# Summing the squares of a LayerNorm: eight chunks through TensorE, or two chunks that VectorE has added up, in two parts of a 24-tile feed-forward pipeline

## The chip, the cores and the metric

The kernel runs on the 8 cores of one Trainium2 chip. Every core runs the same program on a sequence of its own. The metric is the device time of the slowest core, in microseconds (us). Each core has a TensorE (PE, matmuls), a VectorE (DVE), a ScalarE (ACT), a GpSimd (POOL) and a SyncE (SP, which starts most DMAs here).

## The reference

One "macaron" layer over x of shape 8 x 2048 x 1024: half a feed-forward network, a state-space mixer, half the same feed-forward network again. Cut to what matters here:

```
x = x + 0.5 * ffn(layernorm(x), ...)
x = x + attn(layernorm(x), ...)
x = x + 0.5 * ffn(layernorm(x), ...)

def ffn(h):
    for blk in range(3):
        y = h @ W[2*blk].T + bias + lora
        y = layernorm(y)
        y = gelu(y)
        h = (y @ W[2*blk+1].T + bias + lora) + h
    return h
```

The feed-forward weights W arrive as 4-bit integers with scales. A layernorm needs, for each token, the mean and the mean of the squares over the 1024 features. Both are sums over features, and the features lie across partitions.

## The kernel before, in words

A core holds one sequence, 2048 tokens, as `hb`: features on partitions in 8 chunks of 128, tokens along the free dimension, bf16. Tokens are cut in 4 tiles of 512. The feed-forward network is called twice (call 0 before the mixer, call 1 behind it). One call is 3 blocks x 4 token tiles = 12 tiles, n = 0 to 11; N = 12*call + n numbers them over both calls. A tile has two linears, phase (1,n) and phase (2,n), each of 8 output chunks (`och`) of 8 matmuls 128x512. The phases follow each other as (1,0), (1,1), (2,0), (1,2), (2,1), and so on (`PHASES`), so (1,n+1) stands between (1,n) and (2,n).

Every engine has its instructions in an order written out by hand, and runs them strictly in that order; semaphores tie the engines together. The output chunks go through three PSUM banks in turn: before its fourth chunk from now TensorE waits until the bank is read (`pe_bank_free`). In phase (1,n) ScalarE reads the bank out to `ybuf` (`act_ev`, L1380); in phase (2,n) VectorE reads it and adds it to `hb` (`dve_res`, L964).

The norm between the two linears. VectorE squares the 8 chunks of a tile in two instructions of 128x2048 (`dve_sq`, L916, into `sqb`), at the end of its part of phase (1,N). TensorE then sums them over features with matmuls by a matrix of ones, 8 of them of 128x512 (`pe_stat`, L452), in phase (2,n) for the tile N = n+1, behind `och` 1 in call 0 and behind `och` 2 in call 1. ScalarE makes the inverse root (`act_r`, L1385, L1390), VectorE scales `ybuf` with it (`dve_norm`, L954, placed behind `dve_res` of `och` 4), and ScalarE applies the gelu (L1397). In call 1 (N >= 12) VectorE adds each half of the squares to itself twice, 128x1024 and 128x512 (L922, L925), so that 512 columns are left of 2048, and TensorE needs 2 matmuls (L445).

In call 0, phases (1,0) to (1,9), the weights are dequantized beside all this, four rows k a phase: VectorE multiplies (L856), TensorE makes the low-rank part (`pe_deq`, L431, behind `och` 1, 3, 5 and 7), and VectorE adds the two (`dve_deq_add`, L879 or L883). The fourth add of a phase waits for the matmuls behind `och` 7 and stands in VectorE's order directly ahead of the squares:

```
                for i in range(4):
...
                        dve_deq_add(e, k0 + i)
...
                dve_sq(e, N, 0)
                dve_sq(e, N, 1)
```

GpSimd waits for each of these adds and issues DMAs (the weight's copy to memory, L1693, and casts of other weights, L1697 and L1699). Behind the last one it multiplies the mixer's output weights, a 128x2048 tensor at a time (`pool_wout`, L1671). In phase (2,8) VectorE prepares constants for that between the squares and its first `dve_res`: `dve_mprep` (L995, L997) and `dve_wprep` (L890 to L896).

The norm of a call's input (numbered L: 0 to 3 call 0, 4 to 7 the mixer, 8 to 11 call 1; `pe_ln`, `act_ln_sq`, `dve_ln_mid`, `dve_ln_apply`). Its statistics are two sums: of the tile (8 matmuls, L411) and of its squares (8 matmuls, L417). For L = 10 and 11, which TensorE makes inside phases (1,0) and (1,1) of call 1 behind `och` 4, `dve_ln_pairs` adds both down first (L937 to L949, eight instructions a tile), and TensorE needs 2 + 2 matmuls (L401, L406). Behind them come the mean (L818), the variance (L822), and the two passes over the tile (L832, L839).

Of the kernel before, what the change touches and what calls it, by code (L numbers as in the profile page):

```python
# [12 lines left out]
OP = AluOpType  # L13
# [22 lines left out]
        "wof0", "wof1", "wof2", "wof3", "wocc", "wosc", "womm", "wocen", "wost0", "wost1", "oscl",  # L36
        "asp0", "asp1", "yq", "hs", "lq", "cvmm", "xbs", "cdl0", "cdl1", "cdl2", "wo2", "wo3", "wo4")


def build_program():  # L40
# [95 lines left out]
    qf = qi[:].bitcast(F32)  # L136
    hsum = la_sb[:]

# [33 lines left out]
    def bank(i):  # L172
        return ps[:, i * 512:(i + 1) * 512]
# [216 lines left out]
    def pe_ln(e, L):  # L390
        t = L % 4
        ln_in(e, L, 1)
        if L == 8:
            e.wait_ge(s["expe"], 128)
            e.wait_ge(s["ya"], 64)
        if L:
            e.wait_ge(s["lvar"], L)
        if L >= 10:
            for h in range(2):
                e.wait_ge(s["hs"], 4 * (L - 10) + 2 * h + 2)  # L400
                mm = e.matmul(out=bank(5), lhsT=onesb_sb[:], rhs=hsum[:, h * 1024:h * 1024 + 512],  # L401
                              start=h == 0, stop=h == 1)
            mm.then_inc(s["lsum"], 1)
            for h in range(2):
                e.wait_ge(s["lq"], 4 * (L - 10) + 2 * h + 2)
                mm = e.matmul(out=bank(6), lhsT=onesb_sb[:], rhs=lsq[:, h * 2048:h * 2048 + 512],  # L406
                              start=h == 0, stop=h == 1)
            mm.then_inc(s["lsqm"], 1)
            return
        for dc in range(8):  # L410
            mm = e.matmul(out=bank(5), lhsT=onesb_sb[:], rhs=hchunk(dc, t),  # L411
                          start=dc == 0, stop=dc == 7)
        mm.then_inc(s["lsum"], 1)
        for dc in range(8):
            if dc % 4 == 0:
                e.wait_ge(s["xsq"], 2 * L + 1 + dc // 4)
            mm = e.matmul(out=bank(6), lhsT=onesb_sb[:], rhs=lsq[:, dc * 512:(dc + 1) * 512],  # L417
                          start=dc == 0, stop=dc == 7)
        mm.then_inc(s["lsqm"], 1)

    def pe_deq(e, k):
# [13 lines left out]
        mm.then_inc(s["lomm"], 1)  # L435

    def pe_stat(e, N):
        if N:
            e.wait_ge(s["yln"], N)
        else:  # L440
            e.wait_ge(s["bmean"], 3)
        if N >= 12:
            for h in range(2):
                e.wait_ge(s["yq"], 4 * (N - 12) + 2 * h + 2)
                mm = e.matmul(out=bank(7), lhsT=onesb_sb[:], rhs=sqb[:, h * 2048:h * 2048 + 512],  # L445
                              start=h == 0, stop=h == 1)
            mm.then_inc(s["ystat"], 1)
            return
# [28 lines left out]
    def pe_linear(e, call, which, n):  # L477
# [11 lines left out]
        for och in range(8):  # L489
# [18 lines left out]
            if och == 1 and (which, n) == (1, 1):  # L508
                pe_stat(e, call * 12)
            if och == 1 + call and which == 2 and n < 11:  # L510
                pe_stat(e, N + 1)
# [400 lines left out]
    def dve_sq(e, N, h):  # L912
        e.wait_ge(s["yev"], N * 8 + 4 * h + 4)
        if N:
            e.wait_ge(s["ystat"], N)
        e.tensor_tensor(out=sqb[:, h * 2048:(h + 1) * 2048], in0=yhalf(N, h), in1=yhalf(N, h),  # L916
                        op=OP.mult).then_inc(s["ysq"], 1)
        if N >= 12:
            q = sqb[:, h * 2048:(h + 1) * 2048]
            k = 4 * (N - 12) + 2 * h  # L920
            e.wait_ge(s["ysq"], 2 * N + h + 1)
            e.tensor_tensor(out=q[:, 0:1024], in0=q[:, 0:1024], in1=q[:, 1024:2048],  # L922
                            op=OP.add).then_inc(s["yq"], 1)
            e.wait_ge(s["yq"], k + 1)
            e.tensor_tensor(out=q[:, 0:512], in0=q[:, 0:512], in1=q[:, 512:1024],  # L925
                            op=OP.add).then_inc(s["yq"], 1)

    def dve_ln_pairs(e, L):

        for h in range(2):  # L930
            k = 4 * (L - 10) + 2 * h
            ln_in(e, L, h)
            if L > 10:
                e.wait_ge(s["lsum"], L)
            x = hsum[:, h * 1024:(h + 1) * 1024]
            xs = htile(L % 4, h)
            e.tensor_tensor(out=x.rearrange("p (c t) -> p c t", c=2), in0=xs[:, 0:2, :],  # L937
                            in1=xs[:, 2:4, :], op=OP.add).then_inc(s["hs"], 1)
            e.wait_ge(s["hs"], k + 1)
            e.tensor_tensor(out=x[:, 0:512], in0=x[:, 0:512], in1=x[:, 512:1024],  # L940
                            op=OP.add).then_inc(s["hs"], 1)
        for h in range(2):
            k = 4 * (L - 10) + 2 * h
            q = lsq[:, h * 2048:(h + 1) * 2048]
            e.wait_ge(s["xsq"], 2 * L + h + 1)
            e.tensor_tensor(out=q[:, 0:1024], in0=q[:, 0:1024], in1=q[:, 1024:2048],
                            op=OP.add).then_inc(s["lq"], 1)
            e.wait_ge(s["lq"], k + 1)
            e.tensor_tensor(out=q[:, 0:512], in0=q[:, 0:512], in1=q[:, 512:1024],  # L949
                            op=OP.add).then_inc(s["lq"], 1)  # L950

# [90 lines left out]
    def dve_ffn(e, call):  # L1042
# [16 lines left out]
        for which, n in PHASES:  # L1059
            N = call * 12 + n  # L1060
            if which == 1:
                k0 = 8 + 4 * n
                if n >= 10:
                    dve_hook(e, call, n - 10)
                    if call == 0:
                        dve_wout(e, (1, 4)[n - 10])
                if n < 2 and call == 1:
                    dve_ln_pairs(e, 10 + n)
                for i in range(4):
# [1116 lines left out]
```

## Time and profile before

| | us |
|---|---|
| median of 3 runs | 1566.21 |
| lowest, highest | 1560.85, 1567.87 |
| the profiled execution, its own time | 1552.96 |
| span of its slowest core (core 3) | 1551.1 |
| spans of the other cores | 1546.6 to 1550.1 |
| granted TensorE clock, mean | 0.966 to 0.970 |

| engine, core 3 | busy us | share of the span |
|---|---|---|
| PE | 1402.9 | 90% |
| DVE | 959.8 | 62% |
| ACT | 812.6 | 52% |
| POOL | 422.9 | 27% |

Call 0 takes about the first 512 us of the span, the mixer goes to about 1190 us, and call 1 is the rest. A line of the timeline gives start, duration, engine, line of the kernel, operation, output and inputs, and how many instructions are merged; in brackets stands how long the engine was idle before and what released it. The duration of a merged line runs to the modelled end of its last instruction, so the next line may start before it ends. The granted clock is a share of full speed: 1.00 is 2.4 GHz and 0.50 is 1.2 GHz.

### The profile page before, as it was taken

To read this page: it belongs to the slowest core of one execution; us is meant where nothing else is said; L and a number is where in the kernel's file an instruction comes from. 1 tells how busy PE (TensorE), PEld (TensorE's weight loads), DVE (VectorE), ACT (ScalarE), POOL (GpSimd) and SP (SyncE) were. 2 spreads that over 40 slices of the span, in tenths; PEclk is the share of its full clock that TensorE was granted. 3 is DMA by queue.
4 is the path that set the end of the run, shared out by engine and by line. 5 is a ranking of instruction groups with operands and counts; after the bars stand their busy time and mean duration, and the time that the engine had idled before them with its cause. 6 is when DMAs were issued, how large, how long until landed. Compare 5 with 4: busy or idle time off the path is not lost.

```text
span 1551.1 us, 24909 instructions; the slowest of 8 cores (1546.6 to 1551.1 us)
## 1 busy us (share of the span) xinstructions
PE 1402.9 (90%) x7267; PEld 629.6 (41%) x7267; DVE 959.8 (62%) x1230; ACT 812.6 (52%) x1164; POOL 422.9 (27%) x563
## 2 busy tenths in 40 slices
PE   2588899999888786999999999999889899999997
PEld 0233344443444333444444444444334344444443
DVE  4766656666796556568536863786567654534556
ACT  3355445544554556577437743764453664554552
POOL 0011111211222364536724672355343000000000
PEclk9799999999999988899999999999999999999999
DMA  9766486578743635333553454345705201400055
GB/s 266 230 147 170 99 172 134 146 193 212 235 163 104 182 112 137 89 100 105 150 163 100 111 156 158 103 119 163 224 20 183 78 0 55 136 1 1 1 167 186
DMA packets 89896, 204.45 MB, mean 132 GB/s; under 512 B 12404, under 2 KB 21912, under 8 KB 87800
## 3 DMA queue, kind: packets, MB, share of 16 engines
q1 hardware_dynamic: 73976, 148.99, 33.4%
q0 software_dynamic: 14336, 52.21, 13.0%
q10 hardware_dynamic: 1456, 1.67, 0.5%
q8 instruction: 66, 1.08, 0.3%
q14 instruction: 62, 0.51, 0.1%
HBM read 171.99 MB, written 53.87 MB: 146 GB/s over the span
## 4 chain that ended last, share of the span: by engine, by line
PE 74%; DVE 8%; issue 7%; ACT 5%; DMA 3%; POOL 2%; DVEq 0%; SPq 0%; ACTq 0%; POOLq 0%
PE ps L499 36%; PE ps L573 13%; PE ps L725 7%; PE ps L584 3%; PE ps L695 2%; DMA xh<-xin 1%; PE ps L646 1%; ACT ybuf L1397 1%; PE ps L647 1%; PE ps L431 1%; PE ps L411 1%; PE ps L417 1%; PE ps L452 1%; DVE hb L839 1%; DMA wi<-winb 1%
## 5 line engine op out<-in xcount | busy, mean ns | idle before, releaser
L499 PE MATMUL ps<-hb,wbuf 128*128 128x512 bf16 x1536 | 355.6, 390 | 20.5 <-DVE hb L839 10.8
L499 PE MATMUL ps<-ybuf,wbuf 128*128 128x512 bf16 x1536 | 343.7, 381 | 11.6 <-DVE hb L964 3.5
L573 PE MATMUL ps<-hb,wi 128*128 128x512 bf16 x1120 | 266.3, 386 | 11.5 <-DMA wi<-winb 7.2
L499 PEld LDWEIGHTS ps<-hb,wbuf 128*128 128x128 bf16 x1536 | 150.0, 100 | 218.4 <-issue 54.4
L499 PEld LDWEIGHTS ps<-ybuf,wbuf 128*128 128x128 bf16 x1536 | 149.1, 98 | 198.1 <-issue 24.2
L1380 ACT ACTIVATE ybuf<-ps,bc_sb 128x512 bf16<-128x512 f32 x192 | 128.5, 682 | 170.0 <-PE ps L499 169.8
L964 DVE SCALAR_TENSOR_TENSOR hb<-ps,bc_sb,hb 128x512 bf16<-128x512 f32 x192 | 140.1, 748 | 91.9 <-PE ps L499 91.7
L573 PEld LDWEIGHTS ps<-hb,wi 128*128 128x128 bf16 x1120 | 109.1, 99 | 146.5 <-issue 26.1
L1397 ACT ACTIVATE ybuf<-ybuf,lnb_sb,lnw_sb 128x512 bf16<-128x512 bf16 x192 | 138.5, 801 | 0.3
L916 DVE TENSOR_TENSOR sqb<-ybuf 128x2048 bf16<-128x2048 bf16 x48 | 57.8, 1222 | 123.4 <-ACT ybuf L1380 123.4
L1693 POOL DMA_DIRECT2D wdq<-wbuf x48 | 27.2, 567 | 331.2 <-DVE wbuf L883 203.5
L725 PE MATMUL ps<-yb,wo 128*128 128x512 bf16 x512 | 114.9, 379 | 0.0
L1677 POOL DMA_DIRECT2D out<-xh x10 | 7.9, 790 | 367.1 <-DVE xh L972 341.5
L1508 ACT ACTIVATE zs<-ps 128x512 bf16<-128x512 f32 x64 | 37.1, 596 | 101.1 <-PE ps L573 100.9
L1790 POOL TENSOR_TENSOR zs<-yb 128x512 bf16<-128x512 bf16 x64 | 80.3, 1256 | 26.5 <-DVE yb L1221 24.4
L584 PE MATMUL ps<-pre,cd 128*128 128x512 bf16 x288 | 74.7, 386 | 12.1 <-POOL pre L1722 10.2
L1809 POOL TENSOR_TENSOR state<-state,dgt 128x512 f32<-128x512 f32 x64 | 81.5, 1305 | 11.3 <-ACT sbf L1591 10.9
L1171 DVE SCALAR_TENSOR_TENSOR xf<-th,xb 128x512 bf16<-128x512 f32 x64 | 46.9, 734 | 54.8 <-ACT xb L1501 52.5
L1491 ACT CAST pre<-ps 128x512 bf16<-128x512 f32 x72 | 42.1, 585 | 69.9 <-PE ps L573 60.2
L1722 POOL COPY pre<-hal 128x3 bf16<-128x3 bf16 x72 | 26.7, 371 | 180.9 <-ACT pre L1491 180.1
L1397 ACT ACT_TABLE_LOAD x24 | 30.8, 1283 | 85.8 <-DVE ybuf L954 85.8
L1558 ACT ACTIVATE eb<-ps 128x512 bf16<-128x512 f32 x128 | 69.9, 600 | 10.1 <-PE ps L647 9.7
(186 smaller groups left out, 1977.8 us busy)
## 6 DMA issues: line engine op xcount, KB each, us to landing
wi<-winb SPq DMA_DIRECT2D x140, 256.0 KB, 3.2
qi<-wqt SPq DMA_DIRECT2D x32, 512.0 KB, 8.7
xh<-xin SPq DMA_DIRECT2D x16, 1024.0 KB, 11.2
wo<-woutb SPq DMA_DIRECT2D x64, 256.0 KB, 3.7
wdq<-wbuf POOLq DMA_DIRECT2D x48, 256.0 KB, 6.9
wbuf<-wdq SPq DMA_DIRECT2D x48, 256.0 KB, 6.5
out<-xh POOLq DMA_DIRECT2D x10, 1024.0 KB, 6.7
cd<-cdgb SPq DMA_DIRECT2D x72, 128.0 KB, 2.1
```

The costliest lines, as they stand in the source:

```text
L499: mm = e.matmul(out=bank(G % 3), lhsT=wtile(call, w, dc)[:, och * 128:och * 128 + 128], rhs=hchunk(dc, t) if which == 1 else ychunk(n, dc) ...
L573: mm = e.matmul(out=ubank(u), lhsT=wslot(u)[:, dc * 128:(dc + 1) * 128], rhs=hchunk(dc, t), start=dc == 0, stop=dc == 7)
L584: mm = e.matmul(out=ubank(("cv", t, u)), lhsT=dslot(U)[:, i * 128:(i + 1) * 128], rhs=pslot(U)[:, 1 + i:513 + i], start=i == 0, stop=i == 3)
L725: mm = e.matmul(out=ubank(u), lhsT=wohalf(i)[:, j % 8 * 128:(j % 8 + 1) * 128], rhs=yb[:, j * 512:(j + 1) * 512], start=j == 0, stop=j == 15)
L916: e.tensor_tensor(out=sqb[:, h * 2048:(h + 1) * 2048], in0=yhalf(N, h), in1=yhalf(N, h), op=OP.mult).then_inc(s["ysq"], 1)
L964: e.scalar_tensor_tensor(out=hchunk(och, t), in0=bank(G % 3), scalar=bc_sb[:, w * 8 + och:w * 8 + och + 1], in1=hchunk(och, t), op0=OP.add ...
L1171: e.scalar_tensor_tensor(out=conv_dst(t, u), in0=half(th, U), scalar=1.0, in1=half(xb, U), op0=OP.add, op1=OP.mult).then_inc(s["csil"], 1)
L1380: e.activation(out=ychunk(n, och), in_=bank(G % 3), func=AF.Identity, bias=bc_sb[:, w * 8 + och:w * 8 + och + 1], scale=1.0).then_inc(s["y ...
L1397: e.activation(out=ychunk(n, dc), in_=ychunk(n, dc), func=AF.Gelu, bias=lnb_sb[:, c:c + 1], scale=lnw_sb[:, c:c + 1]).then_inc(s["g"], 1)
L1558: e.activation(out=eb[:, (k % 2) * 1024 + hh * 512:(k % 2) * 1024 + hh * 512 + 512], in_=bank(4 + hh), func=AF.Exp).then_inc(s["expe"], 1)
L1790: e.tensor_tensor(out=zslot(t, j), in0=y, in1=y, op=OP.mult).then_inc(s["ysqz"], 1)
L1809: e.tensor_tensor(out=st, in0=st, in1=dgt[:, d0:d0 + 8].unsqueeze(2).to_broadcast([128, 8, 64]), op=OP.mult).then_inc(s["sgm"], 1)
```

## The change

Three edits.

1. Call 0, tiles N = 3 to 9: VectorE adds the eight chunks of squares down to two, as it does in call 1, with the same two instructions per half, and TensorE sums those with 2 matmuls in place of 8.
2. For the same tiles `pe_stat` stands behind `och` 2 of phase (2,n), no longer behind `och` 1. Tiles 0, 1, 2, 10 and 11 of call 0 and all of call 1 stay as they were.
3. Call 1, input norms L = 10 and 11: `dve_ln_pairs` is gone, and TensorE makes both sums with 8 + 8 = 16 matmuls a tile, as for every other tile.

```diff
+    def qpair(N):
+
+        return N - 3 if 3 <= N < 10 else N - 5 if N >= 12 else None
+
     def pe_stat(e, N):
...
-        if N >= 12:
+        if qpair(N) is not None:
             for h in range(2):
-                e.wait_ge(s["yq"], 4 * (N - 12) + 2 * h + 2)
+                e.wait_ge(s["yq"], 4 * qpair(N) + 2 * h + 2)
                 mm = e.matmul(out=bank(7), lhsT=onesb_sb[:], rhs=sqb[:, h * 2048:h * 2048 + 512],
                               start=h == 0, stop=h == 1)
...
-            if och == 1 + call and which == 2 and n < 11:
+            if which == 2 and n < 11 and och == (1 if qpair(N + 1) is None else 2):
                 pe_stat(e, N + 1)
...
     def dve_sq(e, N, h):
...
-        if N >= 12:
+        if qpair(N) is not None:
             q = sqb[:, h * 2048:(h + 1) * 2048]
-            k = 4 * (N - 12) + 2 * h
+            k = 4 * qpair(N) + 2 * h
             e.wait_ge(s["ysq"], 2 * N + h + 1)
             e.tensor_tensor(out=q[:, 0:1024], in0=q[:, 0:1024], in1=q[:, 1024:2048],
                             op=OP.add).then_inc(s["yq"], 1)
...
     def pe_ln(e, L):
...
-        if L >= 10:
-            for h in range(2):
-                e.wait_ge(s["hs"], 4 * (L - 10) + 2 * h + 2)
-                mm = e.matmul(out=bank(5), lhsT=onesb_sb[:], rhs=hsum[:, h * 1024:h * 1024 + 512],
-                              start=h == 0, stop=h == 1)
-            mm.then_inc(s["lsum"], 1)
-            for h in range(2):
-                e.wait_ge(s["lq"], 4 * (L - 10) + 2 * h + 2)
-                mm = e.matmul(out=bank(6), lhsT=onesb_sb[:], rhs=lsq[:, h * 2048:h * 2048 + 512],
-                              start=h == 0, stop=h == 1)
-            mm.then_inc(s["lsqm"], 1)
-            return
...
-    def dve_ln_pairs(e, L):
...
-                if n < 2 and call == 1:
-                    dve_ln_pairs(e, 10 + n)
```

How this moves instructions, at three places (the orders of ScalarE, GpSimd and SyncE are unchanged). TensorE, call 0, phase (2,2), where the statistics of tile 3 are made; `ybuf` is the input of the second linear, `hb` that of the first. Before:

```order
L499 MATMUL ps<-hb,wbuf 128x512 x16
L431 MATMUL ps<-lb_sb,la_sb 128x512 x2
L499 MATMUL ps<-ybuf,wbuf 128x512 x16
L452 MATMUL ps<-sqb,onesb_sb 128x512 x8
L499 MATMUL ps<-ybuf,wbuf 128x512 x48
```

With the change:

```order
L490 MATMUL ps<-hb,wbuf 128x512 x16
L418 MATMUL ps<-lb_sb,la_sb 128x512 x2
L490 MATMUL ps<-ybuf,wbuf 128x512 x24
L436 MATMUL ps<-sqb,onesb_sb 128x512 x2
L490 MATMUL ps<-ybuf,wbuf 128x512 x40
```

Six matmuls are gone, and the two that are left stand 8 matmuls later in the phase. VectorE at the same place, from the fourth dequantizing add of phase (1,3) to the first `dve_res` of phase (2,2). With the change:

```order
L870 SCALAR_TENSOR_TENSOR wbuf<-scb,nm,ps 128x1024
L907 TENSOR_TENSOR sqb<-ybuf 128x2048
L913 TENSOR_TENSOR sqb<-sqb 128x1024
L916 TENSOR_TENSOR sqb<-sqb 128x512
L907 TENSOR_TENSOR sqb<-ybuf 128x2048
L913 TENSOR_TENSOR sqb<-sqb 128x1024
L916 TENSOR_TENSOR sqb<-sqb 128x512
L931 SCALAR_TENSOR_TENSOR hb<-ps,bc_sb,hb 128x512 x5
```

Before, the two squares stood alone between that add and the same five `dve_res`; four adds are new there. TensorE at the start of call 1, phases (1,0) and (1,1), with the change:

```order
L490 MATMUL ps<-hb,wbuf 128x512 x40
L398 MATMUL ps<-hb,onesb_sb 128x512 x8
L404 MATMUL ps<-lsq,onesb_sb 128x512 x8
L490 MATMUL ps<-hb,wbuf 128x512 x40
L436 MATMUL ps<-sqb,onesb_sb 128x512 x2
L490 MATMUL ps<-hb,wbuf 128x512 x24
L398 MATMUL ps<-hb,onesb_sb 128x512 x8
L404 MATMUL ps<-lsq,onesb_sb 128x512 x8
```

Where the x8 rows stand there were x2 before, of `la_sb` (the sums that VectorE had made) and of `lsq`.

## Rows read from the trace of the kernel before

**Rows 1.** Page, part 1: busy us, share of the span, instructions.

```profile
PE 1402.9 (90%) x7267; PEld 629.6 (41%) x7267; DVE 959.8 (62%) x1230; ACT 812.6 (52%) x1164; POOL 422.9 (27%) x563
```

**Rows 2.** Busy time of each engine from 170 to 384.04 us (call 0).

```profile
170.00:384.04 214.04, 210.59 (x937) 87.31 (x935) 129.36 (x154) 98.08 (x133) 38.01 (x72) 0.99 0.73 166
```

**Rows 3.** Timeline of TensorE, phase (2,2): start us, us, engine, line, what.

```profile
189.00 3.63 PE L499 MATMUL ps<-ybuf,wbuf 128*128 128x512 bf16 x16
192.47 1.89 PE L452 MATMUL ps<-sqb,onesb_sb 128*128 128x512 bf16 x8
194.19 10.52 PE L499 MATMUL ps<-ybuf,wbuf 128*128 128x512 bf16 x48
```

**Rows 4.** Timeline of VectorE, from the fourth dequantizing add of phase (1,3).

```profile
189.19 1.28 DVE L879 SCALAR_TENSOR_TENSOR wbuf<-scb,nm,ps 128x1024 bf16<-128x1024 f32 x1 [2.75 <-PE ps L431]
190.38 2.36 DVE L916 TENSOR_TENSOR sqb<-ybuf 128x2048 bf16<-128x2048 bf16 x2
```

**Rows 5.** Timeline of VectorE, call 1: tile 12's squares, and what follows its last add.

```profile
1209.07 1.22 DVE L916 TENSOR_TENSOR sqb<-ybuf 128x2048 bf16<-128x2048 bf16 x1
...
1214.00 0.69 DVE L937 TENSOR_TENSOR la_sb<-hb 128x1024 bf16<-128x1024 bf16 x1
```

**Rows 6.** Timeline of TensorE, call 1, phases (1,0) to (2,0).

```profile
1199.15 0.60 PE L401 MATMUL ps<-la_sb,onesb_sb 128*128 128x512 bf16 x2
...
1211.77 0.38 PE L445 MATMUL ps<-sqb,onesb_sb 128*128 128x512 bf16 x1 [2.57 <-DVE sqb L925]
1214.23 0.58 PE L445 MATMUL ps<-sqb,onesb_sb 128*128 128x512 bf16 x1 [2.09 <-DVE sqb L925]
1214.61 8.03 PE L499 MATMUL ps<-hb,wbuf 128*128 128x512 bf16 x24
...
1235.38 8.79 PE L499 MATMUL ps<-ybuf,wbuf 128*128 128x512 bf16 x40 [1.09 <-DVE hb L964]
```

**Rows 7.** Timeline of GpSimd, the first DMA behind the add of rows 4.

```profile
191.03 0.58 POOL L1693 DMA_DIRECT2D wdq<-wbuf  x1 [2.55 <-DVE wbuf L879]
```

**Rows 8.** Timeline of VectorE, call 1: an add of `dve_ln_pairs` beside GpSimd's work.

```profile
1195.31 1.32 DVE L940 TENSOR_TENSOR la_sb<-la_sb 128x512 bf16<-128x512 bf16 x1
```

**Rows 9.** Timelines of TensorE and VectorE, phase (2,4), where tile 5's statistics are made.

```profile
254.13 2.35 DVE L916 TENSOR_TENSOR sqb<-ybuf 128x2048 bf16<-128x2048 bf16 x2
254.65 3.61 PE L499 MATMUL ps<-ybuf,wbuf 128*128 128x512 bf16 x16 [1.76 <-DVE wbuf L883]
259.83 10.52 PE L499 MATMUL ps<-ybuf,wbuf 128*128 128x512 bf16 x48
```

**Rows 10.** Timelines of all engines, phase (2,8), where tile 9's statistics are made.

```profile
383.60 2.35 DVE L916 TENSOR_TENSOR sqb<-ybuf 128x2048 bf16<-128x2048 bf16 x2
384.04 3.62 PE L499 MATMUL ps<-ybuf,wbuf 128*128 128x512 bf16 x16 [1.68 <-DVE wbuf L883]
385.82 3.60 POOL L1671 TENSOR_TENSOR wbuf<-wbuf,nwc_sb 128x2048 f32<-128x2048 f32 x1 [0.53 <-ACT scb L1406]
385.87 3.58 DVE L995 TENSOR_SCALAR cbh<-cbh 128x18 f32<-128x18 f32 x1
390.95 2.07 DVE L964 SCALAR_TENSOR_TENSOR hb<-ps,bc_sb,hb 128x512 bf16<-128x512 f32 x3
391.84 2.54 PE L499 MATMUL ps<-ybuf,wbuf 128*128 128x512 bf16 x11 [0.74 <-DVE hb L964]
```

**Rows 11.** Timelines of GpSimd and VectorE, the same multiply beside a VectorE pass.

```profile
434.02 4.40 POOL L1671 TENSOR_TENSOR qi<-qi,nwc_sb 128x2048 f32<-128x2048 f32 x1 [11.28 <-ACT scb L1406]
435.53 3.97 DVE L832 TENSOR_TENSOR hb<-hb,lr_sb 128x2048 bf16<-128x2048 bf16 x1
```

**Rows 12.** Core 0's timeline of TensorE, call 1: where rows 6 have 1214.61.

```profile
1211.55 7.44 PE L499 MATMUL ps<-hb,wbuf 128*128 128x512 bf16 x24
```

**Rows 13.** Timelines of VectorE, call 1: variance of L = 10, second squares of tile 13.

```profile
1201.47 0.69 DVE L822 SCALAR_TENSOR_TENSOR v_sb<-ps,v_sb 128x512 f32<-128x512 f32 x1 [0.83 <-ACT v_sb L1364]
1229.90 1.23 DVE L916 TENSOR_TENSOR sqb<-ybuf 128x2048 bf16<-128x2048 bf16 x1 [3.97 <-ACT ybuf L1380]
```

More of the change, by code:

```diff
@@ L36 @@
         "wof0", "wof1", "wof2", "wof3", "wocc", "wosc", "womm", "wocen", "wost0", "wost1", "oscl",
-        "asp0", "asp1", "yq", "hs", "lq", "cvmm", "xbs", "cdl0", "cdl1", "cdl2", "wo2", "wo3", "wo4")
+        "asp0", "asp1", "yq", "cvmm", "xbs", "cdl0", "cdl1", "cdl2", "wo2", "wo3", "wo4")
 def build_program():
@@ L136, in build_program @@
     qf = qi[:].bitcast(F32)
-    hsum = la_sb[:]
     nwb = scb[:].bitcast(BF16)[:, 0:2 * D]
@@ L926, in dve_sq @@
                             op=OP.add).then_inc(s["yq"], 1)
-    def dve_ln_pairs(e, L):
[L930 to L950, printed above, removed]
     def dve_norm(e, N, h):
```

## The prediction

> **What bounds the kernel now.** I read the page first, for which engine could be the bound, then the windows over the part that is changed, then the timelines of TensorE and VectorE side by side where the sums stand. TensorE is busy 90% of the span, VectorE 62% [rows 1]. In the changed part of call 0 the reader should see 210.59 us of TensorE in a window of 214.04 [rows 2]: only 3.4 us are idle, so each matmul taken out is worth its full time there, as long as nothing makes TensorE wait. VectorE is busy 129 us of the same 214, so on average there is room. Whether there is room at the one place where the new adds stand, the share doesn't tell.
>
> At that place VectorE is late. Phase (2,2) starts on TensorE at 189.00 [rows 3]. VectorE waits for the low-rank matmuls behind `och` 7 of the phase before, starts the fourth dequantizing add at 189.19, and gets to the squares only at 190.38, 1.38 us into the phase [rows 4]. All of this hangs on TensorE's own order, so it is the same each tile, and a faster TensorE does not win VectorE a head start.
>
> **The change part by part.** A matmul at full clock takes 0.216 us (16 in 3.47 from 189.00 to 192.47; the 8 of a sum 1.72) [rows 3]. Six fewer in seven tiles are 42 x 0.216 = 9.1 us; twelve more in two tiles of call 1 are 5.2 us. Those are the gross terms. What each comes to:
>
> *Tiles 3, 4, 6, 7, 8.* The squares with the adds take VectorE 4.93 us in call 1, from 1209.07 to the next instruction at 1214.00 [rows 5]. Started at 190.38 they end at 195.31, and only then comes the first `dve_res`, which frees the bank for `och` 3. From the start of a `dve_res` to the matmul that waited for it are 0.89 us (390.95 to 391.84) [rows 10]. So `och` 3 can't start before 195.31 + 0.89 = 196.20. TensorE would be there at 189.00 + 24 x 0.216 + 2 x 0.216 = 194.6. On the way it also waits for the last add: its second sum matmul starts 0.23 behind the chain's end (1214.23 and 1214.00) [rows 5, 6], that is at 195.5, 1.1 us late. Before, `och` 3 started at 194.19 + 1.73 = 195.92 [rows 3]. The tile is thus 0.28 us slower, not 1.3 faster: the six matmuls bought a wait of 1.6 us. The four other tiles have the same pattern. 5 x 0.28 = **+1.4**. The ends for one tile: -1.3 (chain early enough) and +0.28 plus a drop of the clock (below). Behind `och` 3 nothing is late: the inverse root is ready some 10 us into the phase, and `dve_norm` asks for it behind the fifth `dve_res`, at about 11.5.
>
> *Tile 5.* Here TensorE waits at the start of phase (2,4) for the last dequantized row of a weight, and VectorE's squares start at 254.13, 0.52 us ahead of the phase's first matmul at 254.65 [rows 9]. The chain ends at 259.06, `och` 3 may start at 259.95, TensorE arrives at 254.65 + 5.61 = 260.26. Before it started at 259.83 + 1.73 = 261.56. **-1.3**, the whole gain.
>
> *Tile 9.* The start is as good as tile 5's, 383.60 against 384.04, but GpSimd multiplies the output weights from 385.82 on, for 3.60 us, and VectorE's next instruction, 18 columns of `cbh`, lasts 3.58 beside it [rows 10]. The same pair shows up again at 434.02: the GpSimd multiply takes 4.40, and a VectorE pass of 1.2 us takes 3.97 and ends at 439.50, 1.1 behind GpSimd [rows 11]. One waits for the other. In the change the first half's last add (due 385.73, 0.09 ahead of GpSimd) gets through, GpSimd runs to about 389.75, the second square ends 1.1 behind it at 390.85, two adds later it is 392.1. The constants before the first `dve_res` took 1.5 us from the end of the long `cbh` instruction, which is now short, say 0.15. The `dve_res` starts at 393.75 and `och` 3 at 394.6, against 391.84: **+2.8**. If VectorE's adds ran beside GpSimd unhindered, the long `cbh` wait would swallow them, and the term would be 0; these are its ends. TensorE now idles from 389.4 to about 392.3 and again, behind two matmuls, to 394.6. The nearest row is call 1, where TensorE waited 2.57 and 2.09 about one matmul and then needed 8.03 us for 24 matmuls [rows 6] that take 5.2 + 0.16 of tail at full clock: 2.7 us at the lower clock (1.2 GHz). Core 0 needed 7.44, 2.1 more [rows 12]. I take 2.3 between: **+2.3**, ends 0 (a wait of 1.76 left the pace at 16 in 3.61 [rows 9]) and 2.7.
>
> *Call 1, L = 10.* Its sums now start at 1199.15 as before [rows 6], but the second one ends 16 matmuls later, at 1199.15 + 8 x 0.216 + 1.89 = 1202.8. The variance starts about 0.15 behind it, at 1202.9, where it started at 1201.47 [rows 13], and on it hang the two passes over the tile and the squares of tile 12. The chain is 1.4 us later. TensorE, held 2.6 us longer by its matmuls, waits less in front of tile 12's sum (2.57 + 2.09 [rows 6] less 1.2), and comes out 1.4 later. That VectorE loses `dve_ln_pairs` brings nothing here, since it would wait for the sum.
>
> *Call 1, L = 11.* No wait covers these: 12 x 0.216 = +2.6. VectorE was late behind it: the second squares of tile 13 started at 1229.90, 1.4 us into phase (2,0), because ScalarE's gelus had held up its last read-out [rows 13], and TensorE then waited 1.09 at 1235.38 [rows 6]. With 2.6 us more, ScalarE is through, and I count 0.4 of that wait back. Call 1 together 1.4 + 2.6 - 0.4 = **+3.6**. Ends: +0.9 (the clock doesn't fall at tile 12, since the two waits are shorter) and +5.2 (nothing is covered).
>
> Sum: 1.4 - 1.3 + 2.8 + 2.3 + 3.6 = **+8.8 us** on the profiled execution's 1552.96, which lies 13.3 below the median of the runs. The difference carried to the median, 1566.21: **1575.0 us**. Half a per cent is 7.8 us, about what a measurement of this kernel can tell from no change; the forecast lies just above it.
>
> **Two rules weighed.** GpSimd issues DMAs while the new adds run: its first one starts at 191.03 [rows 7], and the pair of squares beside it kept its 2.36 us [rows 4]. Against that, one of the adds of 512 columns in call 1 took 1.32 us beside a DMA issue and a cast of GpSimd [rows 8], where one of 1024 columns takes 0.69 [rows 5]: I estimate 0.4 for 512, and 0.9 of delay. I take no delay; 0.9 in five tiles would be +4.5. The Trainium skill (SBUF — State Buffer, "Who interferes with whom") infers that a `tensor_tensor` takes only the read side that it shares with GpSimd, while DMA descriptors need the write side; by that the sum keeps its zero here, and the cast alone explains the 1.32.
>
> TensorE's pace decides what the matmuls weigh, and the timeline gives 0.216 us each at full clock [rows 3]. The Trainium skill (TensorE: Matmul & The Clock Gate, "Back-to-back issue gap") gives about 0.131 us for 512 columns in a real stream. By that, L = 11 would cost 1.6 in place of 2.6 and tile 5 gain 0.8 in place of 1.3, and the sum would be 8.3; the trace's own pace is used.
>
> **The rivals.**
>
> *A. As forecast*, +6.5 to +12: 0.42.
>
> *B. The same waits, but cheaper.* The clock holds at tile 9 (-2.3), or at tile 12 of call 1 (-2.7), or the delay of tile 9 is taken back where TensorE waits later anyway. For it: waits of 1.7 us left the clock alone [rows 9]. Against it: two waits with almost nothing between did not [rows 6]. +2 to +6.5, 1571: 0.29.
>
> *C. VectorE is in time* (the other side: not slower). If the adds ended before TensorE has done `och` 2, at 194.2 in tile 3, six tiles would give 6 x -1.3 = -7.8; with call 1's +3.6 and tile 9 at 0 that is -4.2, 1562. It decides at a chain of 4.93 - 1.6 = 3.3 us or a start at 188.8. For it stands only that VectorE is idle a third of the time; against it both timelines [rows 4, 5]: 0.10.
>
> *D. The clock falls in the five tiles too.* Each has now two waits, 1.1 and 0.4, in 2 us. At 1.5 to 2.3 us a fall, 7.5 to 11.5 more, 1584: 0.12. Against it: a single wait of 1.76 did nothing [rows 9].
>
> *E. GpSimd's DMAs hold the adds up*, +4.5, 1580: 0.07.
>
> That the change doesn't do what it says I exclude: the order of the instructions shows the adds and the matmuls.
>
> **How the numbers follow.** Above 7.8 lie three quarters of A, all of D and E: 0.31 + 0.12 + 0.07 = 0.50 slower. Below it in size lie the rest of A, B and nearly all of C: 0.46 within 0.5%. What scatter is left gives 0.04 faster. The range leaves out the lower part of C and the upper of D: +17 at the top; at the bottom B's +2, less what the runs before scatter around their median (5 us): 1563 to 1583.
>
> **What would show it.** In tile 3's timeline a wait of TensorE of about 1.1 us between the two sum matmuls, released by the second add, and one of 0.4 at `och` 3, released by `dve_res`; the same in tiles 4, 6, 7, 8; none in tile 5. In phase (2,8) a square or add of some 3.7 us beside GpSimd's multiply, `och` 3 some 2.8 us later, and a granted clock under 1.00 behind it. In call 1 tile 12's waits shortened to about 1.8 and 2.2. The prediction is wrong if TensorE shows no wait at the sums of tiles 3 to 8, if VectorE's squares with adds in call 0 take less than 4 us, or if phase (2,8) keeps its length.

## The result, and the profile after

The changed kernel takes 1567.1 us (median of 21 runs, 1561.9 at the least), the kernel before on the same chip 1559.6 (21 runs). The ratio is 1.0036, 95% interval 1.0022 to 1.0050: slower by **5.6 us** (3.4 to 7.8). That is a real loss, and it lies within half a per cent. The medians take in all executions, some of which are several per cent longer because one die runs at a lower clock; every ratio here, and every difference in us worked out from one, leaves those out, so it need not be the difference of the medians. The forecast's 1575.0 was 1566.21 + 8.8: its base, a median of three runs, was itself 6.6 us above the median of 21, and its sum was 3.2 us above the measured difference.

The profiled execution's slowest core is core 2, with a span of 1564.7 us. Its distance of 13.6 us to the span before is more than the change: in this execution cores 0 to 3 ran for some 15 us from about 1346 us on at a granted clock of 0.81, which cost them about 2.7 us each (82 matmuls in 20 us where the other cores did 94). The change does not touch that place, so the two spans are not compared; the stages are.

The page, part 1 (core 2: busy us, share of the span, instructions), which answers to [rows 1]:

```profile
PE 1412.4 (90%) x7249; PEld 630.9 (40%) x7249; DVE 966.5 (62%) x1242; ACT 812.8 (52%) x1164; POOL 419.8 (27%) x563
```

VectorE has 12 instructions more (28 new adds, 16 of `dve_ln_pairs` gone) and TensorE 18 fewer (42 matmuls out, 24 in). TensorE is busy 9.5 us longer all the same, some 2.7 of them from that stretch: fewer matmuls, more of them at the lower clock.

**Tile 3.** Timeline of TensorE, core 3, phase (2,2) (start us, us, engine, line, what, wait before it); it answers to [rows 3]:

```profile
186.83 5.35 PE L490 MATMUL ps<-ybuf,wbuf 128*128 128x512 bf16 x24
192.02 0.38 PE L436 MATMUL ps<-sqb,onesb_sb 128*128 128x512 bf16 x1
193.37 0.38 PE L436 MATMUL ps<-sqb,onesb_sb 128*128 128x512 bf16 x1 [0.96 <-DVE sqb L916]
194.03 6.20 PE L490 MATMUL ps<-ybuf,wbuf 128*128 128x512 bf16 x28 [0.28 <-DVE hb L931]
```

Timeline of VectorE there, which answers to [rows 4]:

```profile
187.02 1.28 DVE L870 SCALAR_TENSOR_TENSOR wbuf<-scb,nm,ps 128x1024 bf16<-128x1024 f32 x1 [2.75 <-PE ps L418]
188.22 1.22 DVE L907 TENSOR_TENSOR sqb<-ybuf 128x2048 bf16<-128x2048 bf16 x1
...
192.79 0.43 DVE L916 TENSOR_TENSOR sqb<-sqb 128x512 bf16<-128x512 bf16 x1
193.13 2.06 DVE L931 SCALAR_TENSOR_TENSOR hb<-ps,bc_sb,hb 128x512 bf16<-128x512 f32 x3
```

From the first square to the first `dve_res` it is 193.13 - 188.22 = 4.91 us, where 4.93 was taken from call 1. `och` 3 starts 194.03 - 186.83 = 7.20 us into the phase; the prediction had 196.20 - 189.00 = 7.20. The two waits are where they were forecast: 0.96 at the sum, 0.28 at `och` 3.

**Tile 5.** TensorE, phase (2,4), answering to [rows 9]; first core 3, then core 0:

```profile
253.04 5.34 PE L490 MATMUL ps<-ybuf,wbuf 128*128 128x512 bf16 x24 [1.84 <-DVE wbuf L874]
258.21 0.59 PE L436 MATMUL ps<-sqb,onesb_sb 128*128 128x512 bf16 x2
258.64 8.80 PE L490 MATMUL ps<-ybuf,wbuf 128*128 128x512 bf16 x40
```

```profile
255.19 6.81 PE L490 MATMUL ps<-ybuf,wbuf 128*128 128x512 bf16 x23 [2.05 <-DVE wbuf L874]
261.83 0.59 PE L436 MATMUL ps<-sqb,onesb_sb 128*128 128x512 bf16 x2
```

Core 3 has no wait behind the first matmul of the phase: the whole 1.3 us are won. In cores 0, 2 and 4 the granted clock fell behind the wait at the start (one matmul's record is missing in core 0, so its wait shows as 2.05; in cores 2 and 4 it is 1.84). The windows of core 0 show it (window, us, busy us and matmuls of TensorE, then the other engines; the 1.00 and 0.50 behind POOL's column are the granted clock, so 0.50 is 1.2 GHz):

```profile
250.00:253.00 3.00, 3.00 (x15) 1.09 (x12) 0.37 (x1) 1.93 (x3) 1.07 (x2) 1.00 0.77 221
...
256.00:259.00 3.00, 3.00 (x8) 1.06 (x7) 2.69 (x5) 0.00 (x0) 0.08 (x1) 0.50 1.20 257
```

**Tile 9.** Timeline of VectorE, GpSimd and TensorE in core 2, phase (2,8), answering to [rows 10]:

```profile
386.55 7.03 PE L490 MATMUL ps<-ybuf,wbuf 128*128 128x512 bf16 x24 [1.69 <-DVE wbuf L874]
...
388.33 3.79 POOL L1636 TENSOR_TENSOR wbuf<-wbuf,nwc_sb 128x2048 f32<-128x2048 f32 x1 [0.53 <-ACT scb L1371]
...
388.57 4.63 DVE L907 TENSOR_TENSOR sqb<-ybuf 128x2048 bf16<-128x2048 bf16 x1
...
394.44 0.17 DVE L962 TENSOR_SCALAR cbh<-cbh 128x18 f32<-128x18 f32 x1
...
394.67 0.38 PE L436 MATMUL ps<-sqb,onesb_sb 128*128 128x512 bf16 x1 [0.88 <-DVE sqb L916]
```

and TensorE alone, in a longer window of the same core, and then in core 3:

```profile
397.01 5.30 PE L490 MATMUL ps<-ybuf,wbuf 128*128 128x512 bf16 x16 [1.96 <-DVE hb L931]
```

```profile
381.87 5.34 PE L490 MATMUL ps<-ybuf,wbuf 128*128 128x512 bf16 x24 [1.69 <-DVE wbuf L874]
...
390.00 0.38 PE L436 MATMUL ps<-sqb,onesb_sb 128*128 128x512 bf16 x1 [2.57 <-DVE sqb L916]
392.33 6.30 PE L490 MATMUL ps<-ybuf,wbuf 128*128 128x512 bf16 x16 [1.96 <-DVE hb L931]
```

The second square takes 4.63 us beside GpSimd's multiply, where a square alone takes 1.22, and the 18 columns of `cbh` that had taken 3.58 are back at 0.17. `och` 3 starts 10.46 us into the phase in core 2 (397.01 - 386.55) and in core 3 (392.33 - 381.87), although core 2 ran its 24 matmuls at a lower clock (7.03 against 5.34): VectorE sets that point, and TensorE's lost time came out of its wait (0.88 in place of 2.57). Before it was 7.80, so the delay is 2.66. Only the 16 matmuls behind it count: 5.0 to 5.3 us in seven cores, 6.30 in core 3, against 3.62 at full clock.

**Call 1.** TensorE, core 2, phases (1,1) to (2,0), answering to [rows 6]:

```profile
1223.26 0.38 PE L436 MATMUL ps<-sqb,onesb_sb 128*128 128x512 bf16 x1 [1.84 <-DVE sqb L916]
1225.71 0.38 PE L436 MATMUL ps<-sqb,onesb_sb 128*128 128x512 bf16 x1 [2.08 <-DVE sqb L916]
1225.93 7.03 PE L490 MATMUL ps<-hb,wbuf 128*128 128x512 bf16 x24
...
1248.03 8.79 PE L490 MATMUL ps<-ybuf,wbuf 128*128 128x512 bf16 x40 [0.82 <-DVE hb L931]
```

**The stages.** Medians over the 8 cores, in us, each from the first matmul of a phase to the first of another. Where a kernel leaves a stage alone it repeats from run to run within a few tenths. The last two rows trade up to 0.6 between them, but their sum, 53.5 before, repeats within 0.1. The third came out between 108.9 and 111.2 in the runs of this study. The mixer behind it is not touched, takes 675 to 679 us and moves by some 3 us from core to core and from execution to execution, which blurs the whole.

| stage | before | after | moved |
|---|---|---|---|
| (2,2) to (2,8): tiles 3 to 8 | 195.0 | 195.1 (196.7 to 196.9 in cores 0, 2, 4) | +0.1, mean +0.7 |
| phase (2,8): tile 9 | 17.7 | 21.8 | +4.1 |
| (1,10) to the mixer | 110.3 | 110.5 | +0.2 |
| call 1 up to (2,0): L = 10, 11 | 37.3 | 40.9 | +3.6 |
| phase (2,0) of call 1 | 16.2 | 15.2 | -1.0 |

The four changed stages make +6.8 in the medians, and with the third row +7.0, inside the interval of the whole (3.4 to 7.8).

### The profile page after: what moved, and what is told of

It is laid out like the page before. It is cut to its first block, busy times and chain, and to the rows that moved or that the text cites. A ratio compares the mean times of both kernels' runs of the same rounds, so it can differ in the third digit from the quotient of the medians.

```text
span 1564.7 us, 24891 instructions; the slowest of 8 cores (1551.2 to 1564.7 us)
## 1 busy us (share of the span) xinstructions
PE 1412.4 (90%) x7249; PEld 630.9 (40%) x7249; DVE 966.5 (62%) x1242; ACT 812.8 (52%) x1164; POOL 419.8 (27%) x563
## 4 chain that ended last, share of the span: by engine, by line
PE 74%; DVE 8%; issue 7%; ACT 4%; DMA 3%; POOL 2%; DVEq 0%; SPq 0%; ACTq 0%; POOLq 0%
PE ps L490 36%; PE ps L564 14%; PE ps L716 7%; PE ps L575 3%; PE ps L686 2%; PE ps L398 1%; PE ps L404 1%; DMA xh<-xin 1%; DVE sqb L907 1%; PE ps L418 1%; PE ps L637 1%; PE ps L638 1%; PE ps L702 1%; DMA wi<-winb 1%; ACT ybuf L1362 1%
## 5 line engine op out<-in xcount | busy, mean ns | idle before, releaser
L490 PE MATMUL ps<-ybuf,wbuf 128*128 128x512 bf16 x1536 | 351.3, 386 | 14.1 <-DVE hb L931 5.9
L907 DVE TENSOR_TENSOR sqb<-ybuf 128x2048 bf16<-128x2048 bf16 x48 | 61.8, 1292 | 127.2 <-ACT ybuf L1345 127.2
```

What stands on the lines that cost most here:

```text
L490: mm = e.matmul(out=bank(G % 3), lhsT=wtile(call, w, dc)[:, och * 128:och * 128 + 128], rhs=hchunk(dc, t) if which == 1 else ychunk(n, dc) ...
```

## The experiments

**Each half of the change alone.** Theory: tile 9 and the two norms carry the loss, and the tiles 3 to 8 are a draw. The first kernel has edits 1 and 2:

```diff
+        return N - 3 if 3 <= N < 10 else N - 5 if N >= 12 else None
...
-            if och == 1 + call and which == 2 and n < 11:
+            if which == 2 and n < 11 and och == (1 if qpair(N + 1) is None else 2):
```

> Edits 1 and 2 alone (call 0's adds and the moved sums; call 1's input norms as before). Theory 1 (VectorE's chain stands behind the fourth dequantizing add and ends too late): tiles 3 to 8 give 1.4 - 1.3 = 0, tile 9 costs 2.7 and 1 to 2.7 for the clock, so +4 us against the kernel before (+2.5 to +5.5), with the waits of 1.0 and 0.3 in tiles 3, 4, 6, 7, 8. Rival (the adds are covered, and call 1 alone makes the loss): -4 us or better.

Measured: 1558.8 against 1554.8, ratio 1.0025 (1.0013 to 1.0036), +3.9 us; by stages 195.15 and 21.96 (+4.4). The sums in call 0 cost 4 us, and in the medians all of it is tile 9's; in cores 1, 2 and 6 the clock fell at tile 5 too.

The second has edit 3:

```diff
-                if n < 2 and call == 1:
-                    dve_ln_pairs(e, 10 + n)
...
-        if L >= 10:
-            for h in range(2):
-                e.wait_ge(s["hs"], 4 * (L - 10) + 2 * h + 2)
...
```

> Edit 3 alone (sixteen matmuls for L = 10 and 11; call 0 as before). Theory 1: L = 10 costs 1.4, L = 11 costs 2.6, of which 0.4 to 1.5 come back from the wait at phase (2,0): +2.5 us (+2 to +3.6). Rival (nothing covered, 24 matmuls of 0.216): +5.2 us. If it were 0, VectorE's freed time would be worth as much as the matmuls.

Measured: 1555.7, ratio 1.0005 (0.9994 to 1.0016), +0.8 us (-0.9 to +2.5); by stages 40.9 + 15.2 = 56.1 against 53.5, +2.6. The 5.2 us that uncovered matmuls would cost are excluded; the stages' 2.6 is at the edge of the interval.

**The squares earlier.** If the chain stands too late in VectorE's queue, and not too heavily on the engine, half of it belongs into the wait that VectorE has anyway ahead of the fourth dequantizing add (2.75 us in [rows 4]). Edits 1 and 2 with:

```diff
                         dve_deq_mean(e, k0 + i)
+                        if i == 3 and qpair(N) is not None:
+                            dve_sq(e, N, 0)
                         dve_deq_add(e, k0 + i)
...
-                dve_sq(e, N, 0)
+                if call == 1 or qpair(N) is None:
+                    dve_sq(e, N, 0)
                 dve_sq(e, N, 1)
```

> Edits 1 and 2, and in tiles 3 to 9 VectorE squares and adds the first half ahead of the fourth dequantizing add, where it waits 2.9 us for TensorE anyway. Theory 1: only 2.5 us of chain are left behind the add, the waits at the sums and at och 3 go in tiles 3 to 8, six tiles give -1.3 each, tile 9 gives 0: -7.8 us (-6 to -10). Rival (the saving is lost to something else than the place of the chain, for instance ScalarE or the clock): within 2 us of edits 1 and 2 alone.

Measured: 1546.9 against 1554.8, ratio 0.9942 (0.9925 to 0.9958), **-9.0 us**. All engines in core 4, tile 3 (the lines of VectorE and TensorE):

```profile
188.22 1.22 DVE L920 TENSOR_TENSOR sqb<-ybuf 128x2048 bf16<-128x2048 bf16 x1
...
190.86 5.35 PE L503 MATMUL ps<-ybuf,wbuf 128*128 128x512 bf16 x24
191.05 1.28 DVE L883 SCALAR_TENSOR_TENSOR wbuf<-scb,nm,ps 128x1024 bf16<-128x1024 f32 x1 [0.29 <-PE ps L431]
...
194.36 0.42 DVE L929 TENSOR_TENSOR sqb<-sqb 128x512 bf16<-128x512 bf16 x1
194.71 1.40 DVE L968 SCALAR_TENSOR_TENSOR hb<-ps,bc_sb,hb 128x512 bf16<-128x512 f32 x2
...
196.05 0.59 PE L449 MATMUL ps<-sqb,onesb_sb 128*128 128x512 bf16 x2
```

The first half of the chain ran in VectorE's wait, whose rest is 0.29; the last add is done at 194.78, and both sum matmuls run at 196.05 without a wait. (2,2) to (2,8) takes 187.6 in place of the 195.0 before: 7.4 of the 7.8 us that six tiles can give (189.0 in cores 2, 4 and 5, where the clock fell at tile 5). Phase (2,8) takes 17.9: the second square there no longer decides, since it is through before GpSimd's multiply starts, and what waits for the multiply is `cbh` again (3.58). The same instructions, half of them moved by one place, make the difference between a loss of 4 and a gain of 9 (by the stages alone 7.2; the interval of the whole is 6.5 to 11.7).

**Tile 9.** The changed kernel, with tile 9's sums as before:

```diff
-        return N - 3 if 3 <= N < 10 else N - 5 if N >= 12 else None
+        return N - 3 if 3 <= N < 9 else N - 6 if N >= 12 else None
```

> The changed kernel with tile 9 of call 0 as before (8 matmuls, no adds, behind och 1). Theory 1 (VectorE's second square waits for GpSimd's multiply, and TensorE's clock falls in that gap): phase (2,8) is 3 to 5 us shorter than in the changed kernel, the whole is +2.5 us against the kernel before. Rival (the wait is taken back behind phase (2,8), where TensorE waits for ScalarE and VectorE anyway): the whole stays at +5.6 us, that of the changed kernel.

Measured: 1559.8 against 1554.8, ratio 1.0029 (1.0018 to 1.0040), +4.5 us. Phase (2,8) is back at 17.7, 4.1 shorter; the stretch behind it, (1,10) to the mixer, took 111.2. Since that stretch scatters as much by itself, whether part of tile 9's delay is taken back there is not settled. The whole (2.8 to 6.2) takes in the rival's 5.6 and just misses the theory's 2.5. What tile 9 costs in its own phase is shown; how much of it the whole keeps is not.

**GpSimd out of the way.** If the square is long only because of GpSimd's multiply, it is 1.22 again when the multiply starts later. The changed kernel, with GpSimd's first multiply behind the first `dve_res` of (2,8):

```diff
                 if kind == "w":
+                    if i == 0:
+                        e.wait_ge(s["res"], 65)
                     pool_wout(e, i)
```

> The changed kernel; GpSimd's first multiply of the output weights waits for the first dve_res of phase (2,8). Theory 1 (VectorE's second square stands still for that multiply): the square takes 1.2 us in place of 4.6, och 3 starts 7.1 us into the phase, the clock stays up, and phase (2,8) is 17.0 us long (17.7 before the change, 21.8 to 23.1 with it). Rival (the chain of 4.9 us and the constants behind it are late by themselves): 20 us or more. The whole: +2 us against the kernel before.

Measured: 1556.9 against 1552.8, ratio 1.0021 (0.9986 to 1.0056), too wide an interval to tell it from the changed kernel's +5.6; but phase (2,8) takes 17.0 in place of 21.8. All engines in core 3:

```profile
384.26 1.22 DVE L907 TENSOR_TENSOR sqb<-ybuf 128x2048 bf16<-128x2048 bf16 x1
...
386.72 0.17 DVE L962 TENSOR_SCALAR cbh<-cbh 128x18 f32<-128x18 f32 x1
...
389.28 3.61 PE L490 MATMUL ps<-ybuf,wbuf 128*128 128x512 bf16 x16 [1.27 <-DVE hb L931]
389.35 3.60 POOL L1636 TENSOR_TENSOR wbuf<-wbuf,nwc_sb 128x2048 f32<-128x2048 f32 x1 [5.86 <-DVE hb L931]
```

The square has its 1.22 us again and `cbh` its 0.17, and the multiply, now from 389.35 on, meets neither. The same wait in the kernel before:

> The kernel before with the same wait of GpSimd. Theory 1: the 18-column instruction (L995) falls from 3.6 to 0.2 us, the first dve_res comes 3.3 us earlier, the wait of 0.74 at och 3 goes, phase (2,8) 17.0 in place of 17.7; the whole -0.7 us, that is, the same within the measurement. Rival (the 3.6 us are the instruction's own, by its form): nothing changes.

Measured: 1553.1 against 1552.8, ratio 1.0002 (0.9992 to 1.0012); phase (2,8) 16.8 (-0.9), and in its timeline of VectorE the 18 columns are short too:

```profile
386.44 0.17 DVE L995 TENSOR_SCALAR cbh<-cbh 128x18 f32<-128x18 f32 x1
```

**Both cures together**, the sums of the early half with this wait and with call 1 as before:

> The early first half of e3 together with GpSimd's wait. Theory 1: tile 9 now gains as well, phase (2,8) 15.5 to 16.4 us, and the whole is -10 us against the kernel before (-8.5 to -11), about 1.5 to 2 better than e3. Rival (tile 9 is held by something behind och 3): -8 us, as e3.

Measured: 1545.9 against 1552.8, ratio 0.9957 (0.9945 to 0.9970), -6.7 us and not -10; phase (2,8) takes 17.2, where 15.5 to 16.4 was expected. TensorE, core 1:

```profile
379.18 7.03 PE L503 MATMUL ps<-ybuf,wbuf 128*128 128x512 bf16 x24 [1.69 <-DVE wbuf L887]
386.05 0.59 PE L449 MATMUL ps<-sqb,onesb_sb 128*128 128x512 bf16 x2
```

Here nothing waits behind the start of the phase any more, but the clock fell behind the 1.69 us at its start, in all 8 cores, and behind the like wait of (2,4) in 5 of them: 7.03 for 24 matmuls in place of 5.34. With no wait left in the phase to absorb it, the 1.7 us count in full. In the kernel with the early half alone it fell at (2,8) in all 8 cores as well, but there `och` 3 waited for `cbh` anyway.

**The wait at the start of (2,4) and (2,8).** It comes from the fourth low-rank pair of phases (1,5) and (1,9), which stands behind `och` 7, so that the last weight row is dequantized too late. The kernel before with that pair one place earlier:

```diff
-            if which == 1 and call == 0 and n < 10 and och % 2 == 1:
-                pe_deq(e, 8 + 4 * n + och // 2)
+            if which == 1 and call == 0 and n < 10 and (
+                    och in (1, 3, 5, 6) if n in (5, 9) else och % 2 == 1):
+                pe_deq(e, 8 + 4 * n + (och + 1) // 2 - (och != 6))
```

> The kernel before with the fourth low-rank pair of phases (1,5) and (1,9) behind och 6 in place of och 7. Theory (TensorE's waits of 1.7 at the start of phases (2,4) and (2,8) come only from VectorE's add behind that pair, and the clock's fall after them in some kernels needs the wait): both waits go, the clock stays at 2.4 GHz in all cores, -3.4 us in the stages up to phase (2,8) and -3.5 of the whole. Rival (another wait takes their place, the weights' copies or the bank): less than 1.5 us.

Measured: ratio 1.0005 (0.9965 to 1.0046), medians 1563.2 and 1553.1. This chip's runs scatter over 37 us, so the whole says nothing. By stages (2,2) to (2,8) is 191.6 in place of 195.0 (-3.4: the two waits are gone), phase (2,8) 18.1.

**All together**: edits 1 and 2, the early half (except in tiles 5 and 9, where the earlier pair leaves room), that pair, `dve_mprep` and `dve_wprep` behind the first `dve_res` of (2,8), and GpSimd's multiply behind the second. Call 1 stays as before.

```diff
+                        if i == 3 and qpair(N) is not None and n not in (5, 9):
+                            dve_sq(e, N, 0)
...
+                if call == 0 and (n, och) == (8, 0):
+                    dve_mprep(e)
+                    dve_wprep(e)
...
+                    if i == 0:
+                        e.wait_ge(s["res"], 66)
```

> Edits 1 and 2 with the first half early in tiles 3, 4, 6, 7, 8; the low-rank pair of (1,5) and (1,9) behind och 6; the constants of phase (2,8) behind its first dve_res, and GpSimd's multiply behind its second; call 1's norms as before. Theory: 5 x -1.3, tile 5 -3.0, tile 9 -3.8, no fall of the clock in either: -13 us against the kernel before (-11 to -15). Rival (VectorE's chain now delays tiles 5 and 9, or the clock falls all the same): -8 to -10 us, as e3.

Measured on that same scattering chip: ratio 0.9946 (0.9909 to 0.9983), though the medians are 1553.3 and 1553.1; stages 183.9 and 15.9, 12.9 us shorter than before. On another chip:

> e10 once more, whose runs on its chip fell into two groups as those of the kernel before did there. By its stages it should be 13 us faster than the kernel before (ratio 0.9915, from 0.990 to 0.993); if the whole stays at 0.994 to 0.995, something outside the stages of call 0 takes 4 to 5 us back, and the mixer's length should show it.

Measured: 1540.8 against 1553.3, ratio 0.9916 (0.9892 to 0.9940), **-13.0 us**, as much as the stages say. It beats both kernels. What TensorE waits for from 180 to 400 us, in core 3 before and in core 7 of this kernel (us in total, times, longest):

```profile
PE ps L499 <- DVE wbuf L883: 3.4, 2, 1.8
PE ps L499 <- DVE hb L964: 0.7, 1, 0.7
```

```profile
PE ps L469 <- ACT scb L1414: 0.9, 1, 0.9
PE ps L503 <- DVE hb L969: 0.2, 1, 0.2
```

and in core 2 of the changed kernel, where the sums' waits stand first:

```profile
PE ps L436 <- DVE sqb L916: 5.6, 6, 1.0
PE ps L490 <- DVE wbuf L874: 3.5, 2, 1.8
PE ps L490 <- DVE hb L931: 3.4, 6, 2.0
```

**The two norms of call 1, one at a time.** The kernel before without `dve_ln_pairs` for L = 10 (the condition in `pe_ln` becomes `L == 11`):

```diff
-        if L >= 10:
+        if L == 11:
...
-                if n < 2 and call == 1:
+                if n == 1 and call == 1:
```

> The kernel before with sixteen matmuls for L = 10 alone; L = 11 keeps VectorE's adds. Theory 1: the chain to tile 12's sum is 1.4 us later, TensorE's 2.6 extra are half covered by its waits there: from the start of call 1 to phase (2,0) 38.7 us in place of 37.3, and edit 3's full 40.9 shows 2.2 to 2.6 for L = 11, where no wait covers it. Rival (the saving of VectorE's time in front of the chain pays for the matmuls): 37.3 or less.

Measured: 1555.7 against 1552.8, ratio 1.0017 (1.0007 to 1.0027), +2.6 us (1.1 to 4.2); stages 38.4 + 16.6, +1.5. TensorE, core 0:

```profile
1230.61 0.38 PE L445 MATMUL ps<-sqb,onesb_sb 128*128 128x512 bf16 x1 [1.84 <-DVE sqb L925]
...
1254.23 8.15 PE L499 MATMUL ps<-ybuf,wbuf 128*128 128x512 bf16 x37 [2.03 <-DVE hb L963]
```

And for L = 11 alone (`if L == 10`, `n == 0`):

> The kernel before with sixteen matmuls for L = 11 alone; L = 10 keeps VectorE's adds. L = 10 alone gave 38.4 + 16.6 us for the stages from the start of call 1 to phase (2,0) and through it, against 37.3 + 16.2, that is +1.4. Both together gave 40.9 + 15.2, +2.6. If the two add up, L = 11 alone is +1.2: 39.9 + 14.9 to 15.2, the 2.6 us of matmuls less what comes back from TensorE's wait at och 3 of phase (2,0), 0.8 to 1.7 long before. Rival (the matmuls of L = 11 are not covered at all, as the prediction's 2.6 - 0.4 has it): +2.2 or more.

Measured: 1554.9 against 1553.3, ratio 1.0009 (0.9998 to 1.0021), +1.4 us (-0.3 to +3.3); stages 40.3 + 15.6, +2.4, where the theory wanted 1.2: it fell, and its rival (2.2 or more) held. TensorE, core 2:

```profile
1214.16 8.01 PE L499 MATMUL ps<-hb,wbuf 128*128 128x512 bf16 x24
...
1237.60 8.79 PE L499 MATMUL ps<-ybuf,wbuf 128*128 128x512 bf16 x40 [1.18 <-DVE hb L964]
```

L = 10 costs 1.5 and L = 11 costs 2.4, but both together 2.6. Part of that can be seen: with L = 10's matmuls the first wait at tile 12's sum is 1.84 and not 2.57, and the 24 matmuls behind it take 6.6 to 7.0 us; without them they take 7.2 to 8.0. And the wait at `och` 3 of (2,0) is 2.03 with L = 10 alone, 1.18 with L = 11 alone and 0.82 with both. What `dve_ln_pairs` of L = 11 holds up is tile 12's `dve_norm`, which stands right behind it in VectorE's queue. VectorE, core 5, with L = 10 alone and then in the changed kernel:

```profile
1217.22 0.42 DVE L948 TENSOR_TENSOR lsq<-lsq 128x512 bf16<-128x512 bf16 x1
1217.56 2.35 DVE L953 TENSOR_TENSOR ybuf<-ybuf,yr_sb 128x2048 bf16<-128x2048 bf16 x2
```

```profile
1216.40 2.36 DVE L921 TENSOR_TENSOR ybuf<-ybuf,yr_sb 128x2048 bf16<-128x2048 bf16 x2 [2.35 <-ACT yr_sb L1355]
```

With the pairs the norm starts 4.29 us behind tile 12's second sum (1213.27 in that core), without them 2.20 (1214.20), as soon as the inverse root is there. ScalarE's gelus follow the norm, its last read-out of tile 13 follows them, and tile 13's second square, released by that read-out in every kernel, starts 2.5 us into phase (2,0) with L = 10 alone and 1.1 with L = 11 alone or both. Whether the missing pairs do this or TensorE's 2.6 us more is not shown, since L = 11's edit brings both at once. The step from 1.18 to 0.82 stays open.

## Why the prediction was right and wrong

The sum was 8.8 us; the changed stages give 6.8 and the whole 5.6. That put the likeliest case just above the half per cent, and the kernel lands just below it. The mechanism held; what failed is the size of two terms, the clock's 2.3 behind tile 9 (1.4 to 1.7 in seven cores) and call 1's 3.6 (2.6), and the base. The 5.6 are in rival B's band, the same waits, but cheaper (+2 to +6.5), though the clock did fall at both of the places that B names, only for less; the stages' 6.8 lie just above it. Step by step:

- **Base.** 1566.21 was the median of three runs; 21 runs give 1559.6. The absolute number inherits these 6.6 us, the largest single error in it.
- **Tiles 3, 4, 6, 7, 8: held.** Waits of 0.96 and 0.28 against 1.1 and 0.4, `och` 3 at 7.20 us as worked out. That the chain's place and not VectorE's load decides was the step that the early half confirmed with 9 us. Rival C (VectorE in time, -1.3 a tile) did not happen here and is what that kernel does. Rival D (the clock falls there too) and rival E (GpSimd's DMAs hold the adds up) did not happen: tiles 3 to 8 together moved by +0.1.
- **Tile 5: held in five cores.** In cores 0, 2 and 4 the clock fell behind the wait at the phase's start and took 1.7 us. The prediction had counted that wait as harmless, since it had been harmless in the trace before; e7 shows the same fall in all cores.
- **Tile 9: mechanism right, price of the clock too high.** The square is held by GpSimd's multiply (4.63 us, cured by the wait in e5), and the delay is 2.66 against 2.8. (The signs named 3.7 for such a square; the working, from the first half's end to 390.85, had some 4.7.) Behind it the lower clock cost 1.4 to 1.7 us in seven cores and 2.7 in core 3, and the stage came to 4.1 in place of 5.1. The 2.3 was taken between core 3 and core 0 of call 1 [rows 6, 12], the two slowest of eight there: the other six needed 7.2 to 7.4 us for the same 24 matmuls.
- **Call 1: 2.6 by stages in place of 3.6.** The waits at tile 12 came out as forecast (1.84 and 2.08 against 1.8 and 2.2). The step that failed is the 0.4 counted back at `och` 3. It rested on the 1.09 of core 3 [rows 6], but in the seven other cores that wait was 1.70 to 1.89, and it fell to 0.82: 0.9 to 1.1 came back, in core 3 only 0.3. The rest is the clock, which the likeliest case left as it was: behind tile 12's shorter waits the 24 matmuls took 6.6 to 7.0 us, before 7.2 to 8.0, so that not the whole 1.4 of the later chain reached the next phase. That the terms of L = 10 and L = 11 may be added was wrong too (1.5 + 2.4 against 2.6).
- **GpSimd's DMAs beside the adds.** Squares and adds from 188.22 to 193.13 took 4.91 us in all, the chain's length in call 1. The Trainium skill (SBUF — State Buffer, "Who interferes with whom") infers that a `tensor_tensor` and the writing of DMA descriptors do not meet, and the trace agrees: three DMA issues of GpSimd, from 188.85 to 190.40, lie inside the chain. It also says that a VectorE instruction with two inputs in SBUF contends with a GpSimd instruction that reads SBUF, and the 4.63 us beside the multiply agree.
- **TensorE's pace.** 24 matmuls took 5.34 us, 0.22 each. The figure of about 0.131 (the Trainium skill, TensorE: Matmul & The Clock Gate, "Back-to-back issue gap") was seen in no stage here.

## What to carry to other kernels

An engine's busy share says nothing on whether added work is hidden; its place in the in-order queue does. Ask what the engine waits for just ahead of the new instructions: half the chain moved into such a wait turned +3.9 us into -9.0 (by the stages +4.4 into -7.2). Before work is put on VectorE, look for a GpSimd pass over SBUF beside it; moving that pass took 4.8 us off a phase. And a removed matmul is worth nothing as long as TensorE's next point is set by another engine; just as little does a lower clock cost there.

For the forecast itself: read a wait in all the cores, not only in the slowest, before a term rests on it, and hold a base of three runs for uncertain by more than the effect.

## What was not expected of the hardware

Waits of 1.7 to 1.8 us at the start of a phase left the clock at 2.4 GHz in all 8 cores of the kernel before [rows 9, 10]. Behind the like waits (1.84 at (2,4), 1.69 at (2,8)) it fell to 1.2 GHz in cores 0, 2 and 4 of the changed kernel, and at (2,8) in all 8 cores of the two kernels with the early half and this wait: 7.03 us for 24 matmuls in place of 5.34. In all of them TensorE had run the same four groups of 16 matmuls and a low-rank pair right ahead of the wait, without another one, over some 16 us. The five kernels that keep both this wait and the old sums of tiles 3 to 9 show no fall at (2,4) in any of 40 cores, the six that keep the wait and have the new sums show it in 20 of 48. What decides it stays open; no run separates it.

VectorE's wait for GpSimd reached the smallest instruction too: 18 columns took 3.58 us beside the multiply and 0.17 without it.
